# Time mixing: affine ahead of the exponents, and the gate by chunk ahead of the denominators

## The chip, the cores and the metric

The kernel runs on one core of a Trainium2 chip. The metric is the device time of one execution in microseconds; several executions are timed and their median is given. Beside that one execution was recorded by the hardware profiler; all rows below come from that one.

The engines, as the profile names them: PE is TensorE (matrix products; PEld its weight loads), DVE is VectorE, ACT is ScalarE, POOL is GpSimd, SP the engine that issues most transfers. Each works through its own list of instructions in order and waits on semaphores that others raise.

## The reference, cut to what matters

The program is a whole two-layer network: time mixing (RWKV-4), a two-expert feed-forward, an attention with pooled keys, and a mixture of 16 experts. The change lies in time mixing alone, with 2048 tokens and 512 channels:

```python
k = jnp.einsum('btd,ed->bte', xk, Wk)
v = jnp.einsum('btd,ed->bte', xv, Wv)
r = jax.nn.sigmoid(jnp.einsum('btd,ed->bte', xr, Wr))
wkv = _wkv(time_decay, time_first, k, v)
mu = jnp.mean(wkv, axis=-1, keepdims=True)
var = jnp.mean(jnp.square(wkv - mu), axis=-1, keepdims=True)
ln = (wkv - mu) * jax.lax.rsqrt(var + LN_EPS) * ln_g + ln_b
rwkv = r * ln
return jnp.einsum('btd,ed->bte', rwkv, Wo)
```

`_wkv` is a recurrence over tokens, `out = (e1 * aa + e2 * vt) / (e1 * bb + e2)`, with exponentials kept in range by a running maximum. Here the affine is `* ln_g + ln_b`, the gate is `r * ln`, the output product is the last line.

## The kernel before

Time mixing (`time_mix_stage`, L942) cuts the 2048 tokens into TB = 4 blocks of BLK = 512 and the 512 channels into KC = 4 chunks of P = 128. Channels lie on the partitions, tokens along the rows, so a chunk of a block is a tile of 128x512. A walk of 16 steps, s = 4 b + c, runs over blocks b and chunks c; every engine has its own `step(s, b, c)`, and the order in which it is written is the order of that engine's instructions. Work on one chunk is spread over several steps, and work on a finished block b - 1 or b - 2 is mixed in.

For chunk s the engines do this:

- TensorE `key(s)`, `value(s)` and, by pairs, `gates(b, pair)`: the k, v and r projections (L1618).
- VectorE `peak(s)`: the running maximum by a scan (L1292), then the exponent `kp - pp` into the buffer `E[s % 2]` (L1296). Since there are two of these buffers, it first waits for `s_num` to be at s - 1, so that the numerator of step s - 2 is done with the same buffer.
- ScalarE `exps(s)`: three clamps and three exponentials (L1502 to L1506).
- VectorE `sums(s - 1)`: a small copy of the carried sums (L1303), two scans (L1307, L1314), two products (L1310, L1312).
- GpSimd `quotient(s - 1)`: the denominator (L1201) and the numerator (L1204, raises `s_num`). ScalarE `first_inverse(s - 2)` inverts the denominator by a logarithm and an exponential (L1511, L1513); GpSimd `first_quotient(s - 2)` multiplies (L1209); VectorE `divide(s - 2)` corrects and writes the tile `wkv` (L1320, L1325).

For a finished block b - 1, during block b: TensorE `mean`, VectorE `centre`, ScalarE `squares`, TensorE `variance`, ScalarE `std`, and in the last step of the block (c = 3) VectorE `norm` (L1340, two halves), ScalarE `affine` (L1540, four chunks), GpSimd `gate` (L1216, two halves of 128x1024, both factors in SBUF), and TensorE `output(j)` for the first two of the block's four token tiles (L1678). `output` 2 and 3 of the block follow at the head of the next step; each waits until VectorE `gate_out` (L1347) has emptied the PSUM bank of the one two before it. `gate_out` multiplies by the SiLU of rows that GpSimd gathered (`gather`, L1223; `silu`, L1548), GpSimd `add_x` (L1230) adds the input, and normalising and transposing the rows follow.

In step c = 3 the written order before is: GpSimd `first_quotient(s - 2)`, `quotient(s - 1)`, `gather`, `gate(b - 1)`; ScalarE `first_inverse(s - 2)`, `exps(s)`, `affine(b - 1)`, `silu`; VectorE in the step after it `peak`, `sums`, a blend of four instructions (L1280), `gate_out` twice. TensorE takes the first two chunks of the gated tile when `s_gt` says that half 0 is done, the other two with half 1. For the last block, VectorE gates half 1 itself (`s_gd`).

Below, block 0 is the block whose gate stands in step 7, block 1 in step 11, block 2 in step 15, block 3 after the walk.

Of the kernel before, what the change touches and what calls it, by code (L numbers as in the profile page):

```python
# [7 lines left out]
ALU = mybir.AluOpType  # L8
# [5 lines left out]
KC = D // P  # L14
T = 2048
NT = T // P
TB = 4
# [924 lines left out]
def time_mix_stage(nc, A, keep, xT_dram, ys_dram, x1_dram, rows_dram, xnT_dram):  # L942
# [14 lines left out]
    with ExitStack() as ctx:  # L957
# [13 lines left out]
        wkv = [a.sb(f"wkv{i}", [P, KC, BLK]) for i in range(2)]  # L971
# [98 lines left out]
        def need(eng, sem, n):  # L1070

            if n > 0:
                eng.wait_ge(sem, n)
# [111 lines left out]
        @block.gpsimd  # L1185
        def _(pool):

            def diff(b):
                need(pool, s_x, 16 * b)
                need(pool, s_mr, KC * b)  # L1190
                for h in range(2):
                    cs = slice(2 * h, 2 * h + 2)
                    nc.gpsimd.tensor_tensor(d[h], x[:, cs, 1:BLK + 1], x[:, cs, 0:BLK], ALU.subtract)\
                      .then_inc(s_d, 1)

            def quotient(s):
                c, e = s % KC, E[s % 2]
                pool.wait_ge(s_e, 3 * s + 3)
                pool.wait_ge(s_bb, s + 1)
                need(pool, s_wkv, s - 1)  # L1200
                nc.gpsimd.tensor_tensor(den[s % 2][:], e[:, NOW, :], state[:, BB, c, 0:BLK], ALU.add).then_inc(s_den, 1)  # L1201
                pool.wait_ge(s_aa, s + 1)
                pool.wait_ge(s_e2v, s + 1)
                nc.gpsimd.tensor_tensor(num[s % 2][:], e2v[s % 2][:], state[:, AA, c, 0:BLK], ALU.add).then_inc(s_num, 1)  # L1204

            def first_quotient(s):
                pool.wait_ge(s_inv, s + 1)
                pool.wait_ge(s_num, s + 1)
                nc.gpsimd.tensor_tensor(num[s % 2][:], num[s % 2][:], inv[s % 2][:], ALU.mult).then_inc(s_quo, 1)  # L1209

            def gate(b, halves=(0, 1)):
                for h in halves:
                    cs = slice(2 * h, 2 * h + 2)
                    pool.wait_ge(s_aff, KC * b + 2 * h + 2)
                    pool.wait_ge(s_rg, KC * b + 2 * h + 2)
                    nc.gpsimd.tensor_tensor(wkv[b % 2][:, cs], wkv[b % 2][:, cs], r[b % 2][:, cs], ALU.mult)\  # L1216
                      .then_inc(s_gt, 1)

            def gather(j):
                t = j % TPB  # L1220
                need(pool, s_y, j - TPB + 1)
                need(pool, s_x1s[t], 16 * (j // TPB))
                nc.gpsimd.indirect_dma_start(  # L1223
                    out=g[t][:], out_offset=None, in_=ys_dram,
                    in_offset=bass.IndirectOffsetOnAxis(ap=keep.pos[:, j:j + 1], axis=0)).then_inc(s_g[t], 16)

            def add_x(j):
                pool.wait_ge(s_ml, j + 1)
                pool.wait_ge(s_xi[j % 2], 16 * (j // 2 + 1))
                nc.gpsimd.tensor_tensor(g[j % TPB][:], g[j % TPB][:], x_in[j % 2][:], ALU.add).then_inc(s_x1, 1)  # L1230

            def step(s, b, c):
                q = b - 2
                if c == 0 and 0 <= q < TB:
                    add_x(TPB * q)
                    add_x(TPB * q + 1)
                if c == 1:
                    if 1 <= b + 1 < TB:
                        diff(b + 1)
                    if 0 <= q < TB:  # L1240
                        add_x(TPB * q + 2)
                        add_x(TPB * q + 3)
                if s >= 2:
                    first_quotient(s - 2)
                if 0 <= s - 1 < STEPS:
                    quotient(s - 1)
                if 0 <= b - 1 < TB:
                    if c == 1:
                        if b == 1:
                            pool.wait_ge(keep.ys_stored, 16 * RT)  # L1250
                        gather(TPB * (b - 1))
                        gather(TPB * (b - 1) + 1)
                    elif c == 2 or (c == 3 and b < TB - 1):
                        gather(TPB * (b - 1) + c)
                    if c == 3:
                        gate(b - 1)
            walk(step)
            first_quotient(STEPS - 2)
            quotient(STEPS - 1)
            gather(11)  # L1260
            first_quotient(STEPS - 1)
            for j in range(8, 12):
                add_x(j)
            gather(12)
            gate(TB - 1, (0,))
            for j in range(13, NT):
                gather(j)
            for j in range(12, NT):
                add_x(j)
# [217 lines left out]
        def _(act):  # L1487
# [27 lines left out]
            def gates(b, pair):  # L1515
                nc.scalar.preload_act_table(ACT.Sigmoid)
                for c in (2 * pair, 2 * pair + 1):
                    act.wait_ge(s_r, KC * b + c + 1)
                    need(act, s_gt, 2 * (b - 1))
                    nc.scalar.activation(r[b % 2][:, c, :], ro[c % 2][:], ACT.Sigmoid).then_inc(s_rg, 1)  # L1520
                nc.scalar.preload_act_table_set(LOG_AND_EXP)

# [42 lines left out]
            def step(s, b, c):  # L1565
                q = b - 2
                if c >= 2 and 0 <= q < TB:
                    high(TPB * q + c - 2)
                elif c < 2 and 0 <= q - 1 < TB:
                    high(TPB * (q - 1) + c + 2)  # L1570
                if s >= 2:
                    first_inverse(s - 2)
                if s < STEPS:
                    exps(s)
                if c == 1 and b < TB:
                    gates(b, 0)
                if c == 2:
                    if b < TB:
                        gates(b, 1)
                    if 0 <= b - 1 < TB:  # L1580
                        squares(b - 1)
                        std(b - 1)
                if c == 3 and 0 <= b - 1 < TB:
                    affine(b - 1)
                    silu(TPB * (b - 1), TPB * (b - 1) + (TPB if b < TB - 1 else TPB - 1))
                if c < 2 and 0 <= q < TB:
                    row_std(2 * q + c)
# [24 lines left out]
        def _(pe):  # L1612
# [47 lines left out]
            def output(j):  # L1660
# [9 lines left out]
                else:  # L1670
                    pe.wait_ge(s_ml, j - 1)
                for k in range(KC):
                    if t == 0 and k % 2 == 0:
                        if k and b == TB - 1:
                            pe.wait_ge(s_gd, 1)
                        else:
                            pe.wait_ge(s_gt, 2 * b + k // 2 + 1)
                    last = nc.tensor.matmul(ro[t % 2][:], wkv[b % 2][:, k, t * P:(t + 1) * P], w[O_][:, k, :],  # L1678
                                            start=(k == 0), stop=(k == KC - 1))
                last.then_inc(s_o, 1)  # L1680
# [2038 lines left out]
```

## Time and profile before

| what | value |
|---|---|
| median of 3 runs | 1948.68 us (1945.14 to 1949.45) |
| profiled execution | 1947.87 us, of it the span of the core 1946.1 us |
| TensorE busy | 1731.9 us, 89% of the span |
| VectorE busy | 1245.1 us, 64% |
| ScalarE busy | 805.9 us, 41% |
| GpSimd busy | 725.2 us, 37% |
| output products of time mixing | 768.5 to 955.0 us from the span's start |

Times in the rows are microseconds from the span's start. A busy engine is one whose instruction has started and not ended; an instruction that is held up by another engine's use of the memory port counts as busy. Time that an engine spends before an instruction, waiting for a semaphore, is given in square brackets with the engine, tile and line whose end released it.

### The profile page before, as it was taken

The numbers are of one execution on the slowest core, as the hardware profiler recorded it, in microseconds if no ns is written. First come the engines' busy times: TensorE is split into PE (matmuls) and PEld (weight loads), VectorE is DVE, ScalarE is ACT, GpSimd is POOL, SyncE is SP. The second block draws the span as 40 slices with busy tenths as digits, with TensorE's granted clock in tenths as the row PEclk, the third lists the DMA queues.
The fourth block names the chain that finished last, engine by engine and source line by source line (L and its number), as shares of the span: only waits on it lengthen the run. The fifth ranks groups of instructions, "written<-read, shape, count | busy, mean of one in ns | idle before, by whom it ended". The sixth has DMA issues, their size and how long they took to land. (4 is left out here: it accounts for less than half of the span.)

```text
span 1946.1 us, 25183 instructions
## 1 busy us (share of the span) xinstructions
PE 1731.9 (89%) x8411; PEld 1361.7 (70%) x8411; DVE 1245.1 (64%) x2001; ACT 805.9 (41%) x1352; POOL 725.2 (37%) x514
## 2 busy tenths in 40 slices
PE   3699999999999998997689967865999999978996
PEld 3588888888888543443368866655888888866785
DVE  6454454454454688897535885662777777767997
ACT  5333333333333356467332213352666666651221
POOL 3145545445445335454322220211322222315554
PEclk7799999999999999998889978877999999998998
DMA  7523323323323500334760132004777787756664
GB/s 263 183 105 115 114 95 128 113 89 123 113 97 134 215 22 22 108 109 147 267 236 1 52 124 110 1 1 148 259 265 271 260 269 266 270 199 227 205 209 136
DMA packets 97741, 295.25 MB, mean 152 GB/s; under 512 B 11569, under 2 KB 14129, under 8 KB 96370
## 3 DMA queue, kind: packets, MB, share of 16 engines
q1 hardware_dynamic: 83650, 248.23, 36.6%
q0 software_dynamic: 14000, 45.89, 7.5%
q8 instruction: 48, 0.79, 0.2%
q14 instruction: 43, 0.35, 0.1%
HBM read 234.83 MB, written 59.24 MB: 151 GB/s over the span
## 5 line engine op out<-in xcount | busy, mean ns | idle before, releaser
L799 DVE TENSOR_TENSOR rows<-rffn_ps_y,rows 128x512 f32<-128x512 f32 x255 | 174.9, 690 | 128.3 <-PE rffn_ps_y L885 124.9
L818 DVE TENSOR_TENSOR rffn_ps_h<-rffn_ps_up,rffn_silu 128x512 f32<-128x512 f32 (+1 forms) x80 | 47.4, 593 | 124.7 <-PE rffn_ps_up L862 124.5
L708 POOL TENSOR_TENSOR rffn_w0l<-lead,rffn_w0h 128x1536 fp32r<-128x1536 f32 x15 | 53.4, 3561 | 156.5 <-ACT rffn_w0h L734 156.5
L2204 POOL COPY moe_idx_now<-token_list 128x2 uint32 (+3 forms) x48 | 10.5, 219 | 245.7 <-PE moe_ps_x L2328 245.7
L2209 POOL DMA_INDIRECT moe_x_in<-xn_rows,moe_idx_now x79 | 90.3, 1143 | 20.1 <-issue 16.8
L2261 ACT ACTIVATE moe_ps_hidden<-moe_ps_hidden,moe_b 128x256 f32<-128x256 f32 (+1 forms) x144 | 57.7, 411 | 75.7 <-PE moe_ps_hidden L2356 75.6
L762 ACT CAST rffn_hT0h<-rffn_ps_h 128x512 fp32r<-128x512 f32 (+1 forms) x48 | 24.8, 516 | 154.1 <-DVE rffn_ps_h L818 124.5
L3312 POOL DMA_INDIRECT att_rows<-ys,pos x64 | 66.6, 1041 | 48.2 <-POOLq L55 31.3
L1678 PE MATMUL mix_ps_ro<-room,mix_wkv 128*128 128x512 f32 x128 | 65.1, 667 | 19.5 <-POOL mix_wkv L1216 17.6
L708 POOL TENSOR_TENSOR rffn_w3l<-lead,rffn_w3h 128x1536 fp32r<-128x1536 f32 x16 | 57.0, 3564 | 66.8 <-ACT rffn_w3h L734 66.8
L708 POOL TENSOR_TENSOR rffn_w4l<-lead,rffn_w4h 128x1536 fp32r<-128x1536 f32 x16 | 56.9, 3556 | 57.6 <-ACT rffn_w4h L734 57.6
L2290 DVE COPY moe_y<-moe_ps_y 128x512 f32<-128x512 f32 x79 | 53.0, 687 | 29.6 <-PE moe_ps_y L2339 25.9
L2282 DVE TENSOR_TENSOR moe_xsl<-moe_ps_x,moe_xsh 128x512 fp32r<-128x512 f32 x79 | 51.6, 685 | 26.9 <-ACT moe_xsh L2241 25.2
L752 ACT ACTIVATE rffn_silu<-rffn_ps_gate 128x512 f32<-128x512 f32 (+1 forms) x96 | 45.5, 474 | 55.7 <-PE rffn_ps_gate L862 54.2
L1678 PEld LDWEIGHTS mix_ps_ro<-room,mix_wkv 128*128 128x128 f32 x128 | 26.9, 216 | 55.0 <-issue 49.0
L762 ACT CAST rffn_hT1h<-rffn_ps_h 128x512 fp32r<-128x512 f32 (+1 forms) x32 | 15.4, 481 | 116.7 <-DVE rffn_ps_h L818 75.5
L1618 PE MATMUL mix_ps_k<-room,lead 128*128 128x512 f32 x128 | 60.1, 615 | 3.5 <-DVE room L1280 3.1
L708 POOL TENSOR_TENSOR rffn_w1l<-lead,rffn_w1h 128x1536 fp32r<-128x1536 f32 x15 | 53.4, 3557 | 21.0 <-ACT rffn_w1h L734 21.0
L708 POOL TENSOR_TENSOR rffn_w2l<-lead,rffn_w2h 128x1536 fp32r<-128x1536 f32 x15 | 53.6, 3572 | 18.4 <-ACT rffn_w2h L734 18.4
L2356 PE MATMUL moe_ps_hidden<-moe_xsh,moe_w_1h 128*128 128x256 f32 x204 | 57.8, 283 | 0.3
L1618 PE MATMUL mix_ps_v<-room 128*128 128x512 f32 x128 | 57.5, 592 | 0.0
L1618 PE MATMUL mix_ps_ro<-room 128*128 128x512 f32 x128 | 56.3, 593 | 0.9 <-DVE mix_g L1347 0.9
(812 smaller groups left out, 6087.6 us busy)
## 6 DMA issues: line engine op xcount, KB each, us to landing
lead<-in_ffn_w SPq DMA_DIRECT2D x80, 768.0 KB, 4.4
moe_raw<-in_moe_w SPq DMA_DIRECT2D x41, 769.5 KB, 5.8
moe_raw<-in_moe_w SPq DMA_DIRECT2D x41, 768.0 KB, 5.9
ys<-moe_y SPq DMA_DIRECT2D x31, 512.0 KB, 3.2
ahead<-xs SPq DMA_DIRECT2D x17, 256.0 KB, 3.3
ys<-rows SPq DMA_DIRECT2D x17, 256.0 KB, 3.9
ys<-moe_y SPq DMA_DIRECT2D x17, 256.0 KB, 4.7
mix_x_in<-in_x SPq DMA_DIRECT2D x16, 256.0 KB, 4.0
```

The lines of the kernel that those rows point to most:

```text
L708: nc.gpsimd.tensor_tensor(w[b][LO][:], raw[m % 2], f32(w[b][HI][:]), ALU.subtract).then_inc(s_w, 1)
L752: nc.scalar.activation(sil[n % 2][:, cols], gb[n % 2][:, cols], ACT.Silu).then_inc(s_sil, 1)
L799: nc.vector.tensor_tensor(y[:, t, :], yb[g % 2][:], y[:, t, :], ALU.add).then_inc(s_yadd, 1)
L818: nc.vector.tensor_tensor(hp[:, cols], ub[n % 2][:, cols], sil[n % 2][:, cols], ALU.mult)\
L1618: last = nc.tensor.matmul(bank[:], w[m][:, k, c * P:(c + 1) * P], mix[m][:, k, :], start=(k == 0), stop=(k == KC - 1))
L1678: last = nc.tensor.matmul(ro[t % 2][:], wkv[b % 2][:, k, t * P:(t + 1) * P], w[O_][:, k, :], start=(k == 0), stop=(k == KC - 1))
L2209: nc.gpsimd.indirect_dma_start(out=x_in[j][tt][:], out_offset=None, in_=xn_dram, in_offset=bass.IndirectOffsetOnAxis(ap=now[j][:, tt:tt + ...
L2261: nc.scalar.activation(hb[f][:, 0:n], hb[f][:, 0:n], ACT.Relu, bias=b1[wj][:, f:f + 1]).then_inc(s_h32, 1)
L2282: nc.vector.tensor_tensor(xs[LO][:, :, cols], xb[bank(i, m, tt)][:], f32(xs[HI][:, :, cols]), ALU.subtract).then_inc(s_x, 1)
L2290: nc.vector.tensor_copy(y[:, tt, :], yb[bank(i, m, tt)][:]).then_inc(s_yc, 1)
L2356: last = nc.tensor.matmul(hb[f][:, 0:cols], w1[wj][p][:, col:col + P], xs[q][:, c, 0:cols], start=(c == 0 and n == 0), stop=(c == KC - 1 a ...
L3312: nc.gpsimd.indirect_dma_start(out=rows[k % 2][s][:], out_offset=None, in_=ys_dram, in_offset=bass.IndirectOffsetOnAxis(ap=keep.pos4[:, s, ...
```

## The change

ScalarE: in step c = 3, `affine(b - 1)` moves from behind `exps(s)` to ahead of it. GpSimd: `gate` works by chunks of 128x512, four for a block, each waiting for its own chunk of the affine and of r; in step c = 3 it moves from behind `quotient(s - 1)` and the gather to a place ahead of both, behind `first_quotient(s - 2)`. For the last block GpSimd gates chunks 0 and 1. TensorE waits for each chunk of the gated tile by itself, except chunks 2 and 3 of the last block, which VectorE gates as before.

```diff
-            def gate(b, halves=(0, 1)):
-                for h in halves:
-                    cs = slice(2 * h, 2 * h + 2)
-                    pool.wait_ge(s_aff, KC * b + 2 * h + 2)
-                    pool.wait_ge(s_rg, KC * b + 2 * h + 2)
-                    nc.gpsimd.tensor_tensor(wkv[b % 2][:, cs], wkv[b % 2][:, cs], r[b % 2][:, cs], ALU.mult)\
+            def gate(b, chunks):
+                for c in chunks:
+                    pool.wait_ge(s_aff, KC * b + c + 1)
+                    pool.wait_ge(s_rg, KC * b + c + 1)
+                    nc.gpsimd.tensor_tensor(wkv[b % 2][:, c, :], wkv[b % 2][:, c, :], r[b % 2][:, c, :], ALU.mult)\
                       .then_inc(s_gt, 1)
...
                 if s >= 2:
                     first_quotient(s - 2)
+                if c == 3 and 0 <= b - 1 < TB:
+                    gate(b - 1, range(KC))
                 if 0 <= s - 1 < STEPS:
                     quotient(s - 1)
...
-                    if c == 3:
-                        gate(b - 1)
...
-            gate(TB - 1, (0,))
+            gate(TB - 1, (0, 1))
...
-                    need(act, s_gt, 2 * (b - 1))
+                    need(act, s_gt, KC * (b - 1))
...
                 if s >= 2:
                     first_inverse(s - 2)
+                if c == 3 and 0 <= b - 1 < TB:
+                    affine(b - 1)
                 if s < STEPS:
                     exps(s)
...
                 if c == 3 and 0 <= b - 1 < TB:
-                    affine(b - 1)
                     silu(TPB * (b - 1), TPB * (b - 1) + (TPB if b < TB - 1 else TPB - 1))
...
-                    if t == 0 and k % 2 == 0:
-                        if k and b == TB - 1:
-                            pe.wait_ge(s_gd, 1)
-                        else:
-                            pe.wait_ge(s_gt, 2 * b + k // 2 + 1)
+                    if t == 0 and k >= 2 and b == TB - 1:
+                        pe.wait_ge(s_gd, 1)
+                    elif t == 0:
+                        pe.wait_ge(s_gt, KC * b + k + 1)
```

On GpSimd, around the gate of block 0 (step 7), the list read so before. `mix_num<-mix_num,mix_inv` is first_quotient, `mix_den` and `mix_num<-mix_e2v` are quotient, `mix_g<-ys` is a gather, `mix_wkv<-mix_wkv,mix_r` the gate, `mix_g<-mix_g,mix_x_in` is add_x:

```order
L1209 TENSOR_TENSOR mix_num<-mix_num,mix_inv 128x512
L1201 TENSOR_TENSOR mix_den<-mix_e,mix_state 128x512
L1204 TENSOR_TENSOR mix_num<-mix_e2v,mix_state 128x512
L1223 DMA mix_g<-ys,pos 128x512
L1216 TENSOR_TENSOR mix_wkv<-mix_wkv,mix_r 128x1024 x2
L1230 TENSOR_TENSOR mix_g<-mix_g,mix_x_in 128x512 x2
```

The denominator and the numerator stood directly behind first_quotient, and the gate came last before the adds. On GpSimd at the same place it now reads:

```order
L1209 TENSOR_TENSOR mix_num<-mix_num,mix_inv 128x512
L1215 TENSOR_TENSOR mix_wkv<-mix_wkv,mix_r 128x512 x4
L1201 TENSOR_TENSOR mix_den<-mix_e,mix_state 128x512
L1204 TENSOR_TENSOR mix_num<-mix_e2v,mix_state 128x512
L1222 DMA mix_g<-ys,pos 128x512
L1229 TENSOR_TENSOR mix_g<-mix_g,mix_x_in 128x512 x2
```

Four gates of half the size stand ahead of the denominator, the numerator and the gather. On ScalarE in the same step the list read so before; `mix_inv` is first_inverse(5), the six `mix_e` are the exponents and exponentials of chunk 7, `mix_wkv<-mix_wkv,mix_vec,mix_neg_g` the affine:

```order
L1513 ACTIVATE mix_inv<-mix_inv,mix_rescale 128x512
L1502 ACTIVATE mix_e<-mix_e,mix_ew 128x512
L1502 ACTIVATE mix_e<-mix_e,mix_negew 128x512
L1502 ACTIVATE mix_e<-mix_e,mix_cap_less_u 128x512
L1504 ACTIVATE mix_e<-mix_e,mix_ew 128x512
L1505 ACTIVATE mix_e<-mix_e 128x512
L1506 ACTIVATE mix_e<-mix_e,mix_cap 128x512
L1540 ACTIVATE mix_wkv<-mix_wkv,mix_vec,mix_neg_g 128x512 x4
```

The affine came last. On ScalarE at the same place it now reads:

```order
L1512 ACTIVATE mix_inv<-mix_inv,mix_rescale 128x512
L1539 ACTIVATE mix_wkv<-mix_wkv,mix_vec,mix_neg_g 128x512 x4
L1501 ACTIVATE mix_e<-mix_e,mix_ew 128x512
L1501 ACTIVATE mix_e<-mix_e,mix_negew 128x512
L1501 ACTIVATE mix_e<-mix_e,mix_cap_less_u 128x512
L1503 ACTIVATE mix_e<-mix_e,mix_ew 128x512
L1504 ACTIVATE mix_e<-mix_e 128x512
L1505 ACTIVATE mix_e<-mix_e,mix_cap 128x512
```

The four affines stand ahead of the six of the exponents. The lists of VectorE and TensorE are the same in both kernels, but for line numbers and TensorE's waits.

## Rows read from the trace of the kernel before

**Rows 1.** Busy time by window: engines with instruction counts, PEclk granted clock, DMA.

```profile
760.00:800.00 40.00, 32.31 (x71) 13.56 (x70) 37.20 (x41) 22.49 (x34) 28.53 (x19) 0.91 0.31 94
```

**Rows 2.** The output products' line: durations min/median/max, and TensorE's waits before them.

```profile
L1678 PE MATMUL mix_ps_ro<-room,mix_wkv x128: 592/592/1192, 768.5 to 955.0; 128*128 128x512 f32 x128
...
  POOL mix_wkv L1216: 17.6, 4
```

**Rows 3.** TensorE in time: start, duration of the group, line, tiles, count, [wait <-releaser].

```profile
737.53 7.03 PE L1618 MATMUL mix_ps_ro<-room 128*128 128x512 f32 x16
...
768.53 16.29 PE L1678 MATMUL mix_ps_ro<-room,mix_wkv 128*128 128x512 f32 x32 [6.80 <-POOL mix_wkv L1216]
...
792.58 7.13 PE L1618 MATMUL mix_ps_ro<-room 128*128 128x512 f32 x16 [0.89 <-DVE mix_g L1347]
...
839.20 16.69 PE L1678 MATMUL mix_ps_ro<-room,mix_wkv 128*128 128x512 f32 x32 [3.83 <-POOL mix_wkv L1216]
...
900.10 1.09 PE L1689 MATMUL bank<-mix_ident,mix_y 128*128 128x128 f32 x4 [5.12 <-DVE mix_part1l L1370]
...
905.98 8.87 PE L1678 MATMUL mix_ps_ro<-room,mix_wkv 128*128 128x512 f32 x16 [4.79 <-POOL mix_wkv L1216]
...
918.57 1.13 PE L1625 MATMUL bank<-mix_wkv,mix_mean_w 128*128 128x512 f32 x2 [0.70 <-DVE mix_wkv L1325]
```

**Rows 4.** GpSimd in time, block 0 (same columns).

```profile
762.28 1.09 POOL L1201 TENSOR_TENSOR mix_den<-mix_e,mix_state 128x512 f32<-128x512 f32 x1
...
763.33 1.54 POOL L1204 TENSOR_TENSOR mix_num<-mix_e2v,mix_state 128x512 f32<-128x512 f32 x1
...
766.02 4.66 POOL L1216 TENSOR_TENSOR mix_wkv<-mix_wkv,mix_r 128x1024 f32<-128x1024 f32 x2
...
777.71 2.50 POOL L1230 TENSOR_TENSOR mix_g<-mix_g,mix_x_in 128x512 f32<-128x512 f32 x2 [7.04 <-DVE mix_g L1347]
```

**Rows 5.** VectorE in time, block 0.

```profile
765.40 0.69 DVE L1296 TENSOR_TENSOR mix_e<-mix_ps_k,mix_state 128x512 f32<-128x512 f32 x1
...
766.01 4.71 DVE L1303 COPY mix_state<-mix_state 128x2 f32<-128x2 f32 x1
...
770.75 1.29 DVE L1307 TENSOR_TENSOR_SCAN mix_state<-mix_e,mix_state 128x512 f32<-128x512 f32 x1
...
776.95 0.69 DVE L1347 TENSOR_TENSOR mix_g<-mix_ps_ro,mix_g 128x512 f32<-128x512 f32 x1
...
777.96 0.69 DVE L1347 TENSOR_TENSOR mix_g<-mix_ps_ro,mix_g 128x512 f32<-128x512 f32 x1 [0.33 <-PE mix_ps_ro L1678]
```

**Rows 6.** ScalarE in time, block 0.

```profile
761.30 2.91 ACT L1540 ACTIVATE mix_wkv<-mix_wkv,mix_vec,mix_neg_g 128x512 f32<-128x512 f32 x4
...
768.44 0.72 ACT L1548 ACTIVATE mix_g<-mix_g,top 128x512 f32<-128x512 f32 x1 [0.97 <-DMA mix_g<-ys,pos]
...
771.14 0.72 ACT L1513 ACTIVATE mix_inv<-mix_inv,mix_rescale 128x512 f32<-128x512 f32 x1
```

**Rows 7.** GpSimd in time, block 1.

```profile
832.94 1.09 POOL L1201 TENSOR_TENSOR mix_den<-mix_e,mix_state 128x512 f32<-128x512 f32 x1
```

**Rows 8.** VectorE in time, block 1.

```profile
841.43 1.28 DVE L1307 TENSOR_TENSOR_SCAN mix_state<-mix_e,mix_state 128x512 f32<-128x512 f32 x1
...
847.63 0.69 DVE L1347 TENSOR_TENSOR mix_g<-mix_ps_ro,mix_g 128x512 f32<-128x512 f32 x1
...
849.13 0.69 DVE L1347 TENSOR_TENSOR mix_g<-mix_ps_ro,mix_g 128x512 f32<-128x512 f32 x1 [0.82 <-PE mix_ps_ro L1678]
...
857.95 0.16 DVE L1303 COPY mix_state<-mix_state 128x2 f32<-128x2 f32 x1
```

**Rows 9.** ScalarE and GpSimd in time, after the gate of block 2.

```profile
909.38 0.63 ACT L1511 ACTIVATE mix_inv<-mix_den 128x512 f32<-128x512 f32 x1
...
910.84 1.27 POOL L1209 TENSOR_TENSOR mix_num<-mix_num,mix_inv 128x512 f32<-128x512 f32 x1 [1.77 <-ACT mix_inv L1513]
```

## The prediction, made before the changed kernel was run

> **What bounds the kernel now.** The change touches one stage, time mixing, so I read that stage and not the shares of the whole span. First the stage's busy times by window [rows 1]: between 760 and 800 us TensorE is busy for 32.31 of 40 us and VectorE for 37.20. TensorE has a hole there, but VectorE has almost none, and its busy time includes instructions that are held up. Then the line of the output products [rows 2]: TensorE waited for GpSimd's gate four times, 17.6 us in all, and its passes last 592 ns at the upper clock level (2.4 GHz) and up to 1192 at the lower (1.2 GHz). Then TensorE in order of time [rows 3]: the four waits are 6.80, 3.83, 4.79 and, near the end, the remaining 2.2 us. A run of 16 passes costs 7.03 without an idle stretch ahead of it (0.429 each, the last 0.59); by that measure the 32 passes of block 0 should take 13.89, and they take 16.29; block 1 takes 16.69, and block 2's 16 passes take 8.87. So each wait of some 4 to 7 us also costs 2.40, 2.80 and 1.84 us of lower clock. On the face of it there are 15 to 20 us to be had.
>
> Last I read who stands behind the gate on the other engines, since that is what a step moved ahead of others must answer to. In block 0 the two gates take 4.66 us of GpSimd, from 766.02 [rows 4]; a VectorE copy of 128x2 elements, issued at 766.01, lasts 4.71 us, just until the gates are over [rows 5]. After that VectorE runs sums(7), blend and gate_out(0), which ends at 776.95 + 0.69 = 777.64. TensorE's output(2) may not start before that. Counting back from the end of the 32 passes (784.82 - 7.03) it started at about 777.8: output(1) and gate_out(0) are done at the same time, and gate_out(1) waits only 0.33 for TensorE. Block 1 is alike: gate_out(4) ends at 848.32, output(6) starts at about 848.9, gate_out(5) waits 0.82 [rows 3, 8]. **The wait at the gate and VectorE's path to gate_out are in balance**, so a faster gate alone buys a later wait for gate_out.
>
> **The change part by part.** *The gate itself, block 0.* GpSimd is free for it when first_quotient(5) is over, 762.28 [rows 4]. A gate of one chunk is not in the trace. Its price is bounded below by the 1.05 us between a denominator's start and the next start, and above by the 1.23 of the in-place add (half of 2.50, less the overlap); half of a 1024-element gate, 4.66 / 2 / 2, is 1.17. I take 1.2. Chunk 0 is gated at 763.5, and TensorE starts output(0) there instead of at 768.53. Its first wait falls from 6.80 to about 1.8, and output(0) and (1) are over at about 772.
>
> *What is queued behind it.* quotient(6), the denominator and numerator of the next chunk, now stands behind the four gates. They end at 762.28 + 4.8 + 0.45, where 0.45 is what one exchange with VectorE cost the numerator today (1.54 against 1.09) [rows 4]; with 1.05 and 1.1 for the pair, num(6) is done at 769.7 instead of 764.87. Who waits for that: peak(8) on VectorE. It writes its exponent (L1296) into the buffer that num(6) reads, and so waits for it. Today L1296 starts at 765.40, half a microsecond after num(6), and nobody sees the wait; now it starts at 769.7. The copy behind it started 0.61 later and takes 0.16 where nothing holds it [rows 5, 8], so the scan of sums(7) starts at 770.5. Today, 770.75. **The stall of the copy becomes a wait of nearly the same length for the numerator.** gate_out(0) and output(2) come 0.2 to 0.3 us earlier, no more. With the bounds (gates of 1.05 to 1.23, exchange 0.45 to 0.7) it is 0.8 earlier to 0.4 later.
>
> *ScalarE.* Four affines ahead of the six exponent instructions: even if ScalarE idled until 761.30, where affine starts today without a wait, they would end at 764.2 and the exponentials 6 x 0.72 = 4.3 later, 768.5, before VectorE reads them at 770.5 [rows 6]. The gather of tile 3 moves behind num(6) too, and silu of that tile waits for it today (0.97); at 4.8 later, inv(6), which ends at 771.86 today, would end at 776.7. GpSimd asks for it only after its two adds, at 777.71 + 2.50 = 780.2 [rows 4, 6]. Both cost nothing, with 2 and 3.5 us of cover.
>
> *The lower clock.* TensorE now idles from about 772 to 777.5, and output(2), (3) run after it. An idle stretch of that length took the clock down three times of three [rows 3], at 1.84 to 2.80 us; I take block 0's 2.40. Before the change that price fell on output(0), (1); now those have cover, and output(2), (3) have none. Together, block 0: -0.3 + 2.4 = +2.1, of which the wait of 0.89 before the R products at 792.58 takes up its length: +1.2.
>
> *Block 1.* GpSimd is free at 832.94 [rows 7], earlier than TensorE (839.20 - 3.83 = 835.37), so the gate's wait goes altogether. But three VectorE instructions fall among these gates; at a third of a microsecond each I add 1.0: num(10) at 832.94 + 4.8 + 1.0 + 1.05 + 1.1 = 840.9, the scan of sums(11) 0.8 later at 841.7, against 841.43 today [rows 8]: +0.3. gate_out(4) ends at 848.6, output(6) starts 0.2 earlier than today and pays the 2.4: +2.2. Nothing takes it up, since TensorE then has no wait until after 894.9 (900.10 - 5.12) [rows 3]. Bounds: a handover free of cost to one of 0.7 each, and 1.84 to 2.80: +1.0 to +4.0.
>
> The Trainium skill, "SBUF — State Buffer" (its reading of the port diagram), says that GpSimd and a VectorE operation with two SBUF inputs exclude each other for a whole instruction. The 4.71 us of the copy agree with the exclusion, but over two gates on end. If each exchange cost GpSimd a whole VectorE instruction, 0.69 for one of this size [rows 5], block 1 would come 1.1 later than I sum; that lies inside the bound above.
>
> *Blocks 2 and 3.* Block 2's gate ends earlier, but what follows hangs on other things: mean(3) waits for the quotient of the last chunk (918.57) [rows 3], which waits on GpSimd for ScalarE's inverse (1.77 us, 910.84), and that comes after silu, at 909.38 [rows 9], with the same work ahead of it in either order. So 0. In block 3 only two gates of GpSimd change, VectorE gates the second half as before, and TensorE waits for it anyway: 0.
>
> Sum: +1.2 + 2.2 = +3.4 us on the profiled execution of 1947.87, so 1951.3; on the median of the runs, 0.8 higher, 1952.1. I say 1951.5. A measurement can tell this kernel from no change at about 0.2%, 3.9 us, so this is within it, but not by much.
>
> **Rivals.** *The gain comes through.* If gate_out(0) and gate_out(4) did not hold TensorE, block 0 would win 6.80 - 1.8 + 2.40 = 7.4 and block 1 3.83 + 2.80 = 6.6: 1934. For it speak the 17.6 us of wait; against it that VectorE is busy or held for 37.20 of 40 us and that L1296 needs the numerator. It could come in part, if VectorE slips its work between the single gates and L1296 is not late: a third of 14 gives 1943. *Slower, at block 2.* With output(8), (9) over some 4 us earlier and the next quotients no earlier, TensorE idles in pieces ahead of mean(3), and the chain from there (mean, centre, squares, variance) has no cover. If the clock is down when mean's last chunk starts at 918.57, that costs about what it cost elsewhere, 2.4, once more: +5.8, 1954. Against it: the pieces are each shorter than the waits after which it fell. *Not what it says:* the gates wait for ScalarE or for first_quotient as before, and TensorE starts no earlier. Nothing in the rows speaks for it in block 1; in block 0 first_quotient(5) does hold the gate, and I have counted that.
>
> **How the numbers follow.** Forecast 0.52, of which 0.42 within 0.2% and 0.10 above (the upper bounds of both blocks: block 0 +2.3, block 1 +4.0). Slower at block 2: 0.30, of which 0.26 slower and 0.04 the same. Gain in part or whole: 0.18, of which 0.14 faster and 0.04 the same. That is faster 0.14, same 0.50, slower 0.36. The range: below, the lower bounds of the forecast, 0 for block 0 and +1.0 for block 1, less the 3.5 by which a single run stood below the median, and 1 towards the gain, 1945; above, +6.3 of both upper bounds with the 2.4 of block 2, 1957. Outside lie the gain's larger half and a little above.
>
> **What would show it.** In the changed profile: TensorE's first output product of block 0 some 5 us earlier against VectorE's steps; L1296 of peak(8) and peak(12) waiting 4 us for mix_num; the 128x2 copy short; TensorE idle for about 5 us ahead of output(2) with gate_out as its releaser, and the passes after it at up to 1192 ns instead of 592; the quotients of block 3 unmoved. I am wrong if output(2) follows output(1) at once, if L1296 starts before the fourth gate is over, or if the clock stays up through the new wait.

## The result, and the profile after

| kernel | median (lowest to highest) | executions | profiled execution's span |
|---|---|---|---|
| before | 1947.16 us (1943.59 to 1951.03) | 20 | 1946.1 us |
| after | 1952.32 us (1947.71 to 1956.35) | 20 | 1950.3 us |

The ratio is 1.0025, with a 95% interval of 1.0019 to 1.0031. The changed kernel is about 5 us slower, a little more than the 0.2% that a measurement can tell from no change. The time lies inside the predicted range.

TensorE of the changed kernel in order of time, in blocks 0, 1, 2 and at the end of the stage (start, duration of the group, line, tiles, count, wait and its releaser; L1677 is the output product, L1678 before; L1688 is the turn, the transposing of finished rows):

```profile
758.04 3.60 PE L1618 MATMUL mix_ps_v<-room 128*128 128x512 f32 x8
763.63 1.10 PE L1677 MATMUL mix_ps_ro<-room,mix_wkv 128*128 128x512 f32 x2 [1.99 <-POOL mix_wkv L1215]
765.22 7.01 PE L1677 MATMUL mix_ps_ro<-room,mix_wkv 128*128 128x512 f32 x14 [0.49 <-POOL mix_wkv L1215]
777.80 9.73 PE L1677 MATMUL mix_ps_ro<-room,mix_wkv 128*128 128x512 f32 x16 [5.57 <-DVE mix_g L1346]
787.37 3.60 PE L1618 MATMUL mix_ps_k<-room,lead 128*128 128x512 f32 x8
794.23 7.03 PE L1618 MATMUL mix_ps_ro<-room 128*128 128x512 f32 x16
...
836.75 1.88 PE L1677 MATMUL mix_ps_ro<-room,mix_wkv 128*128 128x512 f32 x4
...
850.69 9.13 PE L1677 MATMUL mix_ps_ro<-room,mix_wkv 128*128 128x512 f32 x16 [5.56 <-DVE mix_g L1346]
859.66 3.60 PE L1618 MATMUL mix_ps_k<-room,lead 128*128 128x512 f32 x8
...
904.03 1.09 PE L1688 MATMUL bank<-mix_ident,mix_y 128*128 128x128 f32 x4 [5.12 <-DVE mix_part1l L1369]
916.63 0.63 PE L1688 MATMUL bank<-mix_ident,mix_y 128*128 128x128 f32 x4 [2.23 <-DVE mix_part0l L1369]
919.54 1.12 PE L1625 MATMUL bank<-mix_wkv,mix_mean_w 128*128 128x512 f32 x2 [0.56 <-DVE mix_wkv L1324]
922.48 1.59 PE L1625 MATMUL bank<-mix_wkv,mix_mean_w 128*128 128x512 f32 x2 [1.82 <-DVE mix_wkv L1324]
923.87 4.87 PE L1677 MATMUL mix_ps_ro<-room,mix_wkv 128*128 128x512 f32 x8
928.58 3.60 PE L1625 MATMUL bank<-room,mix_mean_w 128*128 128x512 f32 x8
...
958.12 6.59 PE L1677 MATMUL mix_ps_ro<-room,mix_wkv 128*128 128x512 f32 x8 [3.82 <-DVE mix_g L1346]
983.63 0.79 PE L198 MATMUL shared_ps_hid<-xn1h,shared_w0h 128*128 128x512 f32 x1 [11.33 <-DVE shared_w0l L168]
```

The same view of the kernel before, at points that [rows 3] does not have:

```profile
758.13 3.60 PE L1618 MATMUL mix_ps_v<-room 128*128 128x512 f32 x8
784.66 3.60 PE L1618 MATMUL mix_ps_k<-room,lead 128*128 128x512 f32 x8
...
922.96 3.60 PE L1625 MATMUL bank<-room,mix_mean_w 128*128 128x512 f32 x8
951.89 3.70 PE L1678 MATMUL mix_ps_ro<-room,mix_wkv 128*128 128x512 f32 x8 [1.86 <-DVE mix_g L1347]
977.21 0.80 PE L198 MATMUL shared_ps_hid<-xn1h,shared_w0h 128*128 128x512 f32 x1 [10.92 <-DVE shared_w0l L168]
```

TensorE's wait at the gate has shrunk from 6.80 to 1.99 + 0.49 us, and in block 1 it has nearly gone. In its place stand 5.57 and 5.56 us of waiting for gate_out, which the kernel before did not have, and the 16 passes behind it take 9.73 and 9.13 us instead of 7.03: the clock granted to TensorE averages 0.73 and 0.78 of full speed in these two stretches, against 1.00 ahead of the first of them (763.6 to 772.2 us). Set against [rows 3], the lag of the changed kernel grows like this: the R products of block 2 start at 794.23 instead of 792.58, +1.65; the turn behind block 1 at 904.03 instead of 900.10, +3.93; variance(3) at 928.58 instead of 922.96, +5.62; the next stage's first product at 983.63 instead of 977.21, +6.42. The stages behind gave 2.2 us of it back in this pair of executions (span +4.2). They are not touched by the change; from the next stage's first product to the end it takes 968.9 us before, 966.7 after, and 964 to 970 in the profiles of the experiments, so that much of a single span is chance.

GpSimd, then VectorE, of the changed kernel in blocks 0 and 1 (same columns):

```profile
762.22 5.40 POOL L1215 TENSOR_TENSOR mix_wkv<-mix_wkv,mix_r 128x512 f32<-128x512 f32 x4
768.63 1.08 POOL L1204 TENSOR_TENSOR mix_num<-mix_e2v,mix_state 128x512 f32<-128x512 f32 x1
...
834.48 6.03 POOL L1215 TENSOR_TENSOR mix_wkv<-mix_wkv,mix_r 128x512 f32<-128x512 f32 x4
```

```profile
769.81 0.69 DVE L1295 TENSOR_TENSOR mix_e<-mix_ps_k,mix_state 128x512 f32<-128x512 f32 x1 [4.33 <-POOL mix_num L1204]
770.42 0.40 DVE L1302 COPY mix_state<-mix_state 128x2 f32<-128x2 f32 x1
770.85 1.28 DVE L1306 TENSOR_TENSOR_SCAN mix_state<-mix_e,mix_state 128x512 f32<-128x512 f32 x1
777.06 1.28 DVE L1346 TENSOR_TENSOR mix_g<-mix_ps_ro,mix_g 128x512 f32<-128x512 f32 x2
...
842.71 0.69 DVE L1295 TENSOR_TENSOR mix_e<-mix_ps_k,mix_state 128x512 f32<-128x512 f32 x1 [1.87 <-POOL mix_num L1204]
```

The copy that lasted 4.71 us [rows 5] takes 0.40, and ahead of it the exponent waits 4.33 us for the numerator. The scan starts at 770.85 against 770.75, gate_out(0) at 777.06 against 776.95. VectorE's way to gate_out has exchanged one hold-up for another of the same length.

### The profile page after: what moved, and what is told of

The parts are those of the page before. It is cut to its first block and busy times, and to the rows that moved or that the text cites. A ratio compares the mean times of both kernels' runs of the same rounds, so it can differ in the third digit from the quotient of the medians.

```text
span 1950.3 us, 25197 instructions
## 1 busy us (share of the span) xinstructions
PE 1739.4 (89%) x8411; PEld 1364.2 (70%) x8411; DVE 1238.3 (63%) x2001; ACT 806.0 (41%) x1352; POOL 729.4 (37%) x521
## 5 line engine op out<-in xcount | busy, mean ns | idle before, releaser
L1677 PE MATMUL mix_ps_ro<-room,mix_wkv 128*128 128x512 f32 x128 | 69.7, 694 | 19.7 <-DVE mix_g L1346 15.0
L1677 PEld LDWEIGHTS mix_ps_ro<-room,mix_wkv 128*128 128x128 f32 x128 | 27.1, 222 | 59.8 <-issue 32.7
L2355 PE MATMUL moe_ps_hidden<-moe_xsh,moe_w_1l 128*128 128x256 f32 x204 | 56.9, 279 | 0.0
```

The costliest lines, as they stand in the source:

```text
L2355: last = nc.tensor.matmul(hb[f][:, 0:cols], w1[wj][p][:, col:col + P], xs[q][:, c, 0:cols], start=(c == 0 and n == 0), stop=(c == KC - 1 a ...
```

## The experiments

All were timed against the kernel before on the same chip. In the expectations theory A is that of the prediction, and the other letters are its rivals at the time.

| kernel | median | ratio to before (95%) |
|---|---|---|
| chunks, in the old place | 1946.62 | 0.9999 (0.9991 to 1.0008) |
| moved, by half | 1952.72 | 1.0031 (1.0020 to 1.0042) |
| quotient first | 1947.22 | 1.0001 (0.9991 to 1.0011) |
| third buffer for the exponent | 1946.93 | 0.9995 (0.9983 to 1.0007) |
| 24 passes in the wait | 1959.13 | 1.0065 (1.0051 to 1.0079) |
| 12 passes in the wait | 1946.60 | 0.9999 (0.9990 to 1.0008) |
| rows before the blend | 1950.18 | 1.0016 (1.0007 to 1.0025) |
| the same, in the kernel before | 1952.45 | 1.0039 (1.0024 to 1.0053) |
| rows in the gap | 1952.68 | 1.0026 (1.0015 to 1.0037) |
| last block by half | 1954.49 | 1.0039 (1.0027 to 1.0052) |
| quotient first, busy at output(15) | 1946.20 | 0.9994 (0.9985 to 1.0003) |
| the same, busy to the end | 1947.41 | 1.0005 (0.9996 to 1.0014) |

### Which part of the change costs: the move, or the smaller gates

The gate by chunk, in its old place:

```diff
-                if c == 3 and 0 <= b - 1 < TB:
-                    gate(b - 1, range(KC))
...
                         gather(TPB * (b - 1) + c)
+                    if c == 3:
+                        gate(b - 1, range(KC))
```

> The changed kernel with the gate put back to its old place behind quotient and gather; still by chunk, affine still ahead of the exponents. By the runs so far (theory F: gates of 128x512 let VectorE in between two of them, gates of 128x1024 did not): the 128x2 copy takes under 0.5 us instead of 4.71, output(2) follows output(1) without a wait over 1 us, and block 0 ends about 1.5 us later than with the quotient first and the gather behind, since the gates start some 1.7 later: 1947 to 1949. By theory A as it was predicted (the copy is held until the last gate is over): the copy takes 4 us or more, output(2) waits for gate_out some 3 us, 1949 to 1951.

Only the moves, gated by half:

```diff
-                    gate(b - 1, range(KC))
+                    gate(b - 1)
...
-                        pe.wait_ge(s_gt, KC * b + k + 1)
+                        pe.wait_ge(s_gt, 2 * b + k // 2 + 1)
```

> Only the moves of the change: affine ahead of the exponents, gate ahead of the denominators, but gated in two instructions of 128x1024 and waited for by pairs, as in the kernel before. With the run that has the chunks in the old place (1946.6, the same as before), this tells the two parts apart. If the move is what costs (the numerator behind the gate, and VectorE's exponent behind the numerator): L1295's line of peak(8) waits over 3 us for mix_num as in the changed kernel, output(2) waits for gate_out some 4.5 to 5.5 us, 1951 to 1953. If the cost came from four small gates instead of two: 1946 to 1948.

The chunks in the old place cost nothing (1946.62), the move alone costs all of it (1952.72). TensorE and VectorE with the chunks in the old place, block 0:

```profile
768.93 10.03 PE L1677 MATMUL mix_ps_ro<-room,mix_wkv 128*128 128x512 f32 x16 [5.72 <-POOL mix_wkv L1215]
779.46 7.13 PE L1677 MATMUL mix_ps_ro<-room,mix_wkv 128*128 128x512 f32 x16 [0.49 <-DVE mix_g L1346]
```

```profile
767.50 4.98 DVE L1302 COPY mix_state<-mix_state 128x2 f32<-128x2 f32 x1
```

The slow passes (10.03) again stand behind the gate's wait, and output(2), (3) run in 7.13, as in the kernel before. The copy is held for 4.98 us, to the end of the last of the four gates: theory F, that smaller gates let it in between, is wrong here, and A is right on the copy, though not on output(2), which waits 0.49 and not 3, nor on the time, which is below its 1949 to 1951. With the moves alone VectorE and TensorE read like the changed kernel:

```profile
770.07 0.69 DVE L1296 TENSOR_TENSOR mix_e<-mix_ps_k,mix_state 128x512 f32<-128x512 f32 x1 [2.96 <-POOL mix_num L1204]
```

```profile
778.03 8.54 PE L1678 MATMUL mix_ps_ro<-room,mix_wkv 128*128 128x512 f32 x16 [4.70 <-DVE mix_g L1347]
```

These rows are of the fastest execution of that kernel, 1948.87 us, so they show less of the loss than the median does.

### Is the numerator what VectorE waits for

Quotient ahead of the gate:

```diff
+                if 0 <= s - 1 < STEPS:
+                    quotient(s - 1)
                 if c == 3 and 0 <= b - 1 < TB:
                     gate(b - 1, range(KC))
-                if 0 <= s - 1 < STEPS:
-                    quotient(s - 1)
```

> The changed kernel with quotient(s - 1) put back ahead of the gate; gates still by chunk, gather behind them. Theory A (VectorE's way to gate_out sets when output(2) starts): num(6) is done near 765 again, so L1295 of peak(8) no longer waits for it, but the 128x2 copy behind it is held by the four gates instead, to about 769.9 (2.2 us of quotient, then 5.2 of gates, from 762.3), the scan starts at 769.9 to 770.5 against 770.85 in the changed kernel, and output(2) starts at 777 to 777.5 as before. TensorE's wait at the gate is 2.2 us longer than in the changed kernel, its wait ahead of output(2) about 2.5 shorter (3 instead of 5.57). Time 1947 to 1951. Theory B (the later numerator itself is what costs, through the chain of quotients and inverses behind it): all of the 5 us comes back, 1947, and output(2) starts 1 us or more earlier than in the changed kernel.

A third buffer for the exponent (the tiles N in the place of the third part of E):

```diff
-        E = [a.sb(f"e{i}", [P, 3, BLK]) for i in range(2)]
+        E = [a.sb(f"e{i}", [P, 2, BLK]) for i in range(2)]
+        N = [a.sb(f"n{i}", [P, BLK]) for i in range(3)]
...
-                need(dve, s_num, s - 1)
+                need(dve, s_num, s - 2)
```

> The changed kernel with three buffers in turn for the exponent that VectorE writes and the denominator reads, so that L1295 of peak(s) waits for num(s - 3) and not num(s - 2). Theory A: L1295 of peak(8) starts near 765.5 without a wait, the copy behind it is then held by the gates that run until 767.6, and the scan starts at 767.7 to 769.8 instead of 770.85; gate_out(0) and output(2) come 1 to 3 us earlier in block 0, and 1 to 2 in block 1, whose exponent waited 1.87. Time 1947 to 1951 (from 1952.3). Theory C (the wait for the numerator is only in the place of the stall at the memory port: the stall returns at full length, until den and num are over too): the scan stays within 0.4 of 770.85 and the time within 1 us of 1952.

TensorE and VectorE with the quotient first, block 0 (value(8), which stands at 758.04 in the changed kernel, at 756.91):

```profile
756.91 3.60 PE L1618 MATMUL mix_ps_v<-room 128*128 128x512 f32 x8
765.04 15.96 PE L1677 MATMUL mix_ps_ro<-room,mix_wkv 128*128 128x512 f32 x32 [4.54 <-POOL mix_wkv L1215]
780.84 3.60 PE L1618 MATMUL mix_ps_k<-room,lead 128*128 128x512 f32 x8
...
950.06 6.66 PE L1677 MATMUL mix_ps_ro<-room,mix_wkv 128*128 128x512 f32 x8 [3.88 <-DVE mix_g L1346]
```

```profile
764.82 0.16 DVE L1302 COPY mix_state<-mix_state 128x2 f32<-128x2 f32 x1
```

From value(8) to the next keys it takes 23.93 us, against 29.33 in the changed kernel and 26.53 before. In block 0 the wait for gate_out is gone; in block 1 output(6) still waits 2.13 us for it, with the 16 passes behind it at 7.13. The loss is gone: theory B's outcome. Theory A's picture of it was wrong: the copy takes 0.16, not 5 us, although it falls among the gates. The third buffer does likewise: exponent without a wait, copy 0.30 us, output(2) at 775.13 after a wait of 2.77 (in block 1 a wait of 4.22 is left, with 9.81 for the passes behind it), time as before. So the numerator behind the gates is what kept gate_out late. But neither kernel is faster than before, though block 0 is 2.6 us shorter in the first up to the next keys. Of that 1.0 goes at once to a longer wait ahead of the R products (1.90 instead of 0.89), and of the 2.1 us that the profiled execution is ahead at mean(3) 1.8 are given back at the end of the stage, where output(15) waits 3.88 us and then runs in 6.66 instead of 3.70.

### What the new wait costs: the lower clock behind it

Products of constant tiles ahead of output(2) and (6), into a bank that nobody reads there; first 12 of them, then 6. Each is two passes in the trace, so that the first fill was twice as long as the wait:

```diff
                 if c == 0 and 0 <= q < TB:
+                    for _ in range(12):
+                        nc.tensor.matmul(mq[:], w[O_][:, 0, 0:P], w[O_][:, 1, :], start=True, stop=True)
                     output(TPB * q + 2)
```

> The changed kernel with 12 products of constant tiles that nobody reads, on TensorE ahead of output(2) and output(6), in the wait for gate_out (about 5.2 us of products in a wait of 5.57 and 5.56). Theory A (what the new wait costs beyond its length is the lower clock behind it): the 16 passes of output(2), (3) take 7.0 instead of 9.73, those of output(6), (7) 7.0 instead of 9.13; some 2.4 us less in each block, 1947.5. Rival (the passes behind the wait are covered by other waits, and the loss comes from elsewhere): the passes are faster, but the time stays within 1 us of 1952.

> As the run with 12 idle products ahead of output(2) and (6), which took 24 passes and 10.46 us where the wait is 5.57, but with 6 of them (12 passes, 5.2 us at the upper level), so that they fit the wait. Theory A (the lower clock behind the new wait is the larger part of the loss): output(2), (3) and (6), (7) take 7.0 us for 16 passes, start when they did in the changed kernel, and the R products of block 2 start 1.5 to 1.7 us earlier than there; some 3.5 us in all, 1948 to 1949.5. Rival H (the clock only falls at a later wait instead, or the wait itself was the loss): the time stays within 1.5 us of 1952.3.

TensorE with 24 passes:

```profile
772.32 10.46 PE L1708 MATMUL bank<-room 128*128 128x512 f32 x24
782.62 7.03 PE L1677 MATMUL mix_ps_ro<-room,mix_wkv 128*128 128x512 f32 x16
```

The fill took 10.46 us, 4.9 more than the wait, and this twice; that run tells only that the passes behind it take 7.03. With 12 passes it fits. TensorE in that run:

```profile
762.00 1.10 PE L1677 MATMUL mix_ps_ro<-room,mix_wkv 128*128 128x512 f32 x2 [2.00 <-POOL mix_wkv L1215]
770.43 5.31 PE L1708 MATMUL bank<-room 128*128 128x512 f32 x12
776.15 7.13 PE L1677 MATMUL mix_ps_ro<-room,mix_wkv 128*128 128x512 f32 x16 [0.40 <-DVE mix_g L1346]
791.06 7.13 PE L1618 MATMUL mix_ps_ro<-room 128*128 128x512 f32 x16 [0.91 <-DVE mix_g L1346]
...
833.68 1.88 PE L1677 MATMUL mix_ps_ro<-room,mix_wkv 128*128 128x512 f32 x4
847.64 7.13 PE L1677 MATMUL mix_ps_ro<-room,mix_wkv 128*128 128x512 f32 x16 [0.42 <-DVE mix_g L1346]
854.61 3.60 PE L1618 MATMUL mix_ps_k<-room,lead 128*128 128x512 f32 x8
...
917.44 1.13 PE L1625 MATMUL bank<-mix_wkv,mix_mean_w 128*128 128x512 f32 x2 [1.82 <-DVE mix_wkv L1324]
921.83 3.60 PE L1625 MATMUL bank<-room,mix_mean_w 128*128 128x512 f32 x8
```

Output(2) starts no earlier (19.74 us behind value(8), 19.76 in the changed kernel), VectorE's exponents wait 4.33 and 1.87 us for the numerator as there, and TensorE does more work; yet the time is back at 1946.60, below the 1948 to 1949.5 expected. The granted clock is 1.00 over output(2), (3) and over (6), (7), where it was 0.73 and 0.78. From output(0) to the R products it takes 29.06 us instead of 30.60, from output(4) to the next keys 20.93 instead of 22.91, 3.5 us in all. The wait of 0.91 ahead of the R products, 0.89 before, is back too. **What costs is the lower clock behind the waits, not the waits**: with these as long as ever, the median shows no loss against before, to within some 2 us either way (0.9990 to 1.0008).

Not all of the 5.7 us between the two medians is placed by this. From the last two passes of mean(3) to variance(3) it takes 4.39 us here instead of 6.10, 1.71 more. But the kernel with the last block by half (below) is the changed kernel up to there, with its waits unfilled, and it reads:

```profile
924.06 1.12 PE L1628 MATMUL bank<-mix_wkv,mix_mean_w 128*128 128x512 f32 x2 [1.82 <-DVE mix_wkv L1327]
928.45 3.60 PE L1628 MATMUL bank<-room,mix_mean_w 128*128 128x512 f32 x8
```

That is 4.39 as well. So the 1.71 us came in one execution of this program and not in another, and can't be put down to the fill. That the passes in the wait keep the clock up is shown for output(2), (3), (6), (7) alone.

### Can gate_out go first

gate_out(0), (1) ahead of the blends of R, in the changed kernel and in the kernel before:

```diff
-                    if 1 <= b < TB:
-                        blend(R_, b)
                     if 0 <= q < TB:
                         gate_out(TPB * q)
                         gate_out(TPB * q + 1)
+                    if 1 <= b < TB:
+                        blend(R_, b)
```

> The changed kernel with gate_out(0) and gate_out(1) (and 4, 5) ahead of the four blends of R on VectorE. Theory A: gate_out(0) starts about 2.8 us earlier (four blends of some 0.7), at 774.3 instead of 777.06; output(2) follows at about 775; the blends end 1.3 later, which the R products have room for. 2.7 us in each of two blocks, 1947; if the shorter wait of 2.8 us leaves the clock up, 2.6 more in each, 1942. Rival D (the order on VectorE does not matter, since the blends are then waited for by the R products): TensorE's wait moves to the R products, and the time stays within 1 us of 1952.

> The kernel before with the same move of gate_out ahead of the blends of R. Theory A: in it output(1) ends only at about 777.5, so an earlier gate_out(0) starts output(2) at most 0.5 us earlier, while gate_out(1) now holds the blends back until output(1) is over, some 3 us: 1946 to 1951, no gain worth the name. Rival E (gate_out's place alone makes the gain, whatever stands at the gate): as much gained as in the changed kernel with this move, 3 us or more: 1944 or less.

And gate_out(0) in VectorE's wait for the numerator:

```diff
                 dve.wait_ge(s_pp, s + 1)
+                if c == 0 and b >= 2:
+                    gate_out(TPB * (b - 2))
                 need(dve, s_num, s - 1)
```

> The changed kernel with gate_out(0) (and 4) on VectorE ahead of the exponent of peak(8) (and 12), where VectorE waits 4.33 us for the numerator, and gate_out(1) (and 5) ahead of the blends of R. Theory A: gate_out(0) runs in that wait and costs nothing, output(2) follows output(1) at about 772.5 instead of 777.80 and the clock stays up: 5.3 + 2.6 us in block 0, 5.5 + 2 in block 1; the blends of R end 0.7 later, which is covered. Some of it is lost at the end of the stage, where the last blocks hang on transfers (the runs so far lost 2 to 4 us there): 1937 to 1943. Rival (VectorE's own work is what bounds the blocks, so TensorE waits for the R products or the next keys instead): within 2 us of 1950.

TensorE and VectorE with gate_out(0) in the gap:

```profile
776.51 3.70 PE L1678 MATMUL mix_ps_ro<-room,mix_wkv 128*128 128x512 f32 x8 [0.84 <-DVE mix_g L1348]
792.44 9.35 PE L1619 MATMUL mix_ps_ro<-room 128*128 128x512 f32 x16 [5.36 <-DVE mix_g L1348]
```

```profile
768.94 0.69 DVE L1348 TENSOR_TENSOR mix_g<-mix_ps_ro,mix_g 128x512 f32<-128x512 f32 x1 [3.45 <-ACT mix_g L1548]
776.38 2.42 DVE L1279 SCALAR_TENSOR_TENSOR room<-ahead,mix_vec 128x512 f32<-128x512 f32 x2
778.72 3.43 DVE L1279 SCALAR_TENSOR_TENSOR room<-lead,mix_vec,ahead 128x512 f32<-128x512 f32 x2
```

gate_out(0) does fall into the gap, and output(2) follows output(1) at once. But the four blends now take 5.85 us, where they take 2.80 in the changed kernel: they lie beside GpSimd's add_x and the multiplications behind it, which gate_out has released earlier. VectorE is as late as ever at gate_out(2), the R products wait 5.36 for it, and the lower clock (9.35 for 16 passes) falls on them. The milder move does the same: blends of 3.07 + 3.44, the R products waiting 3.13, 1950.18 in the changed kernel; in the kernel before 2.42 + 3.42, waiting 3.00, 1952.45. Neither time lies in a range that a theory had named. For the move into the gap the rival was right in kind (its range, within 2 us of 1950, is missed by 0.7): VectorE's work between two blocks, with what GpSimd takes from it, bounds the block.

### The end of the stage

GpSimd's half of the last block in one instruction again:

```diff
-            gate(TB - 1, (0, 1))
+            pool.wait_ge(s_aff, KC * (TB - 1) + 2)
+            pool.wait_ge(s_rg, KC * (TB - 1) + 2)
+            last2 = wkv[(TB - 1) % 2][:, 0:2]
+            nc.gpsimd.tensor_tensor(last2, last2, r[(TB - 1) % 2][:, 0:2], ALU.mult).then_inc(s_gt, 1)
```

> The changed kernel with GpSimd's share of the last block gated in one instruction of 128x1024, as in the kernel before, and TensorE waiting for both chunks at once there. Theory A as predicted (block 3 costs and gains nothing): the time stays within 1 us of 1952. Theory G (by chunk, the 16 passes of output(12), (13) take 7.40 instead of 8.72 and start earlier against the transfers on which the rows of the last tiles wait, so that TensorE waits 3.82 instead of 1.86 ahead of output(15) and runs it at the lower clock, 6.59 instead of 3.70): output(15) takes 3.7 again, and the time is 1.5 to 3 us shorter, 1949 to 1951.

Quotient first, with 4 products ahead of output(15); and with 12 more behind the last turn:

```diff
             output(14)
+            pe.wait_ge(s_lv, TB)
+            for _ in range(4):
+                nc.tensor.matmul(mq[:], w[O_][:, 0, 0:P], w[O_][:, 1, :], start=True, stop=True)
             output(15)
...
             turn(15)
+            pe.wait_ge(s_ml, NT)
+            for _ in range(12):
+                nc.tensor.matmul(ro[0][:], w[O_][:, 0, 0:P], w[O_][:, 1, :], start=True, stop=True)
```

> The changed kernel with the quotient ahead of the gate, and 4 products that nobody reads (8 passes, 3.4 us) ahead of output(15), where TensorE idled 3.88 us and then ran at the lower level (6.66 us for 8 passes). If the gain of blocks 0 to 2 (some 3 us up to output(12) against the kernel before) is lost again at output(15) through the lower clock: output(15) takes 3.7, gate_out(15) no longer waits 2.26 for it, and the time is 2 us shorter, 1944.5 to 1945.5. If the rows of the last tiles are late through transfers anyway: output(15) takes 3.7, and the time stays within 1 us of 1947.

> As the last, and 12 products more (24 passes, 10.3 us at the upper level) behind the last turn of time mixing, where TensorE idles 11 us ahead of the next stage, whose first ten passes then take 0.63 us instead of 0.39. If the lower clock there is a cost: those ten passes take 0.39, 2.4 us less than the last run. If the 24 passes start at the lower level, or the next stage's first pass waits behind them: within 1 us of the last run, or up to 3 us more.

By half, output(15) does take 3.70 after a wait of only 0.36, as theory G said, but output(12), (13) take 10.13, and the time is no shorter: 1954.49, above what either theory had, though its interval overlaps that of the changed kernel. Output(15) kept busy takes 3.70 as well, and the time is 1946.20: within 1 us of quotient first and, by its interval, not told apart from before either. Which of these waits carries the end of the stage stays open. The fill to the end, TensorE and ScalarE:

```profile
964.14 12.65 PE L1757 MATMUL mix_ps_ro<-room 128*128 128x512 f32 x24
```

```profile
977.99 1.47 ACT L142 CAST shared_w0h<-ahead 128x1536 fp32r<-128x1536 f32 x1 [10.68 <-PEq L55]
```

Its passes start at the lower clock and end at 976.8, and the next stage's first cast on ScalarE waits for TensorE's list to be done (PEq), 10.68 us where it waited 5.85 before. That idle time has no room for a fill of this length. No kernel of the twelve is measurably faster than the one before.

## Why the prediction held, and where it did not

**The balance, right.** A faster gate alone buys a later wait for gate_out: 5.57 us ahead of output(2), about 5 predicted; output(2) starts at 777.80 against about 777.8, predicted 0.3 earlier. The exponent waits 4.33 us for the numerator in block 0. Putting the quotient first, or a third buffer, takes that wait away, and the loss with it. The copy, whose 4.71 us the prediction set beside a rule for two SBUF inputs, has one input, so it does not test that rule.

**The durations, close in block 0, short in block 1.** The four gates took 5.40 us (5.25 summed) and num(6) was done at 769.71 (769.7). In block 1 they took 6.03 (5.8; a whole VectorE instruction for each exchange would have made 6.9). The exponent there waited only 1.87 us, not 4 as "what would show it" said. Before the change it started at 838.02, so that a numerator at 840.9 could hold it up by 2.9 at most; and VectorE's own instructions among the gates were held up as well (the longest took 1.65 us instead of 0.69), so that peak(12) came another 1.2 late. Output(6) starts 1.65 + 0.2 later than before, of which 1.65 is the lag of block 0; predicted was 0.2 earlier. Two bounds of the prediction do not come out of its own terms: in block 0 gate_out comes at most 0.1 later, not 0.4, and block 1 costs +0.6 to +3.7, not +1.0 to +4.0. The 1.65 and 2.3 that were measured lie within either.

**The lower clock, right in kind.** It fell on output(2), (3) with 2.70 us (2.40 taken) and on (6), (7) with 2.10. After the wait that the R products took up, block 0 cost 1.65 (predicted 1.2) and block 1 2.3 (2.2).

**Block 2, set at nothing.** "So 0" held for the quotients: the last pass of mean(3) starts 3.91 us later, which is the lag of blocks 0 and 1 and no more. But the clock was down there in the profiled execution, 1.59 and 4.87 us instead of 1.13 and 3.60, and variance(3) lags by 5.62: 1.7 us that the sum had at nothing and a rival at 2.4. With the last block by half, the same program up to there, the clock stayed up. So the objection that the pieces of idle time are shorter than the waits after which the clock had fallen held in one execution and failed in the other, and how much of the median this term carries is not known.

**Block 3, set at nothing.** The first half of its output gains, then output(15) waits 3.82 instead of 1.86 and takes 6.59 instead of 3.70; by the next stage 0.8 us are lost. The sum was 3.4, all of it from blocks 0 and 1; these gave 3.9 in the profiled execution, and 4.4 from value(8) on in the one with the last block by half. Time mixing as a whole lost 6.4 in the profiled execution, and the medians lie 5.2 apart. The likeliest case was "within 0.2%"; the measured ratio, 1.0019 to 1.0031, lies on and above that bound, so the sign with its 0.36 was nearer than the 0.50 for no change. That 1951.5 came within 0.8 us of the measured 1952.32 is partly luck: the three runs that the prediction started from stood at 1948.68, the twenty in the table at 1947.16, so the rise forecast was 2.8 us and the rise measured 5.2.

## What to carry to other kernels

An idle stretch of TensorE can cost its length and the slower passes behind it. Here, where another engine was late by as much anyway, both were free, and moving the stretch out from under that cover cost the slower passes without any engine having more to do. Before speeding up what one engine waits for, look up which other chain ends at the same time, and what the faster step pushes back on its own engine: here the numerator, and behind it VectorE's next exponent. To tell a wait from its after-effect, fill it with products that nobody reads and see whether the time comes back.

## What was not expected of the hardware

The clock at mean(3): ahead of it TensorE idled in the same pieces in the changed kernel (2.23, 0.56, 1.82 us), in the one with 12 passes in the wait (2.17, 0.56, 1.82) and in the one with the last block by half (2.22, 0.56, 1.82), and the last pair of passes took 1.59, 1.13 and 1.12. The granted clock over this stretch was 0.86 in the first and 1.00 in the other two. The idle pieces alone do not tell whether the clock falls.

The copy of 128x2 elements on VectorE: among four gates of 128x512 in a row it took 4.98 us in block 0 with the chunks in the old place, but 0.16 with the quotient first and 0.30 with the third buffer. With the quotient first the two scans behind it were the longer for it, 2.19 and 2.28 us instead of 1.28. What lets the copy in between two gates has not been settled; the size of the gates alone does not.

The blends of R took 2.80 us for four when GpSimd had nothing to do, and 5.84 to 6.51 beside its additions and multiplications: an order on VectorE that looks free is priced by what GpSimd does at that time.
